# A spectral attention layer and a quantised feed-forward layer: three changes in the order of the work

## The edit

In the attention stage, the tensor engine's order becomes k, q and v projections, `cum`, inverse transform, `carry`; it was k and q projections, `cum`, v projection, `carry`, inverse transform. In the feed-forward stage, the statistics and the normalisation run two tiles ahead, not one, with a fifth buffer for the input tile; the first half of the input's quantisation stands ahead of the first product; the halves of the hidden tile's quantisation (`hquant_a`, `hquant_b`) stand apart, with products between some of them. The load of the input tile goes ahead of the transposes of the hidden tile, and the store is put ahead of the statistics.

```diff
-    NX = 4
+    NX = 5
@@ ffn_sync
-        for t in range(min(NX - 1, NT)):
+        for t in range(min(3, NT)):
             xload(t)
...
             if t + 1 < NT:
                 xT(t + 1)
+            if t + 3 < NT:
+                xload(t + 3)
             hT(t, 0)
             hT(t, 1)
             hT(t, 2)
-            if t + NX - 1 < NT:
-                xload(t + NX - 1)
@@ ffn_gpsimd
         stats2(0)
+        stats2(1)
         for t in range(NT):
-            if t + 1 < NT:
-                stats2(t + 1)
-            if t >= 1:
-                store(t - 1)
+            if t >= 2:
+                store(t - 2)
+            if t + 2 < NT:
+                stats2(t + 2)
+        store(NT - 2)
         store(NT - 1)
@@ ffn_scalar
         xnorm(0)
+        xnorm(1)
         for t in range(NT):
-            silu(t, 0)
-            if t + 1 < NT:
-                xnorm(t + 1)
-            for j in range(1, NJ):
+            for j in range(NJ):
                 silu(t, j)
+                if j == 2 and t + 2 < NT:
+                    xnorm(t + 2)
@@ ffn_vector
-        def hquant(t, m):
+        def hquant_a(t, m):
             o, w = SEC[m]
             n = 3 * t + m
             v.wait_ge(s_h, NJ * t + 2 * m + 2)
             if n >= 1:
                 v.wait_ge(s_hqz, 7 * n)
             quant_a(v, hf[m][:, 0:w], hbm, hsd, hiv, hn[:, 0:w], w, s_hqz, 7 * n)
+
+        def hquant_b(t, m):
+            o, w = SEC[m]
+            n = 3 * t + m
             if n >= 2:
...
+        xstats(1)
         for t in range(NT):
-            nxt = t + 1 < NT
-            if nxt:
-                xstats(t + 1)
+            if t >= 2:
+                tail(t - 2)
+            if t + 1 < NT:
+                xquant_a(t + 1)
             hmul(t, 0)
-            if nxt:
-                xquant_a(t + 1)
+            if t + 1 < NT:
+                xquant_b(t + 1)
             hmul(t, 1)
-            if nxt:
-                xquant_b(t + 1)
+            if t + 2 < NT:
+                xstats(t + 2)
             hmul(t, 2)
-            hquant(t, 0)
+            hquant_a(t, 0)
             hmul(t, 3)
+            hquant_b(t, 0)
             hmul(t, 4)
-            hquant(t, 1)
+            hquant_a(t, 1)
             hmul(t, 5)
-            hquant(t, 2)
-            if t >= 1:
-                tail(t - 1)
+            hquant_b(t, 1)
+            hquant_a(t, 2)
+            hquant_b(t, 2)
+        tail(NT - 2)
         tail(NT - 1)
@@ tensor
                 proj(i, "q", PSA[(4 * i + 1) % 3], s_q)
-            if 1 <= i <= NT:
-                cum(i - 1)
-            if i < NT:
                 if i >= 3:
                     pe.wait_ge(s_x2, i - 2)
                 proj(i, "v", PSA[(4 * i + 2) % 3], s_v)
             if 1 <= i <= NT:
-                carry(i - 1)
+                cum(i - 1)
             if i >= 2:
...
                 inverse(i - 2)
+            if 1 <= i <= NT:
+                carry(i - 1)
         ffn_tensor(pe)
```

## The program it belongs to

```python
def _L0_attn_ref(x, Wq, Wk, Wv):              # x is the layer norm of the input
    q, k, v = x @ Wq.T, x @ Wk.T, x @ Wv.T
    fk = rfft(k); fk = fk / (abs(fk) + EPS)
    fq = rfft(q); fq = fq / (abs(fq) + EPS)
    fv = rfft(v)
    fkv = cumsum(fk * fv, axis=-2)            # running sum over the sequence
    return x + irfft(fkv * conj(fq), n=D)

def _L0_ffn_ref(x, w_gate, w_up, w_down):     # x is the layer norm of the layer above
    # fp4_linear: both operands go through fp4_quant_dequant (blocks of 16, scale max/6)
    h = silu(fp4_linear(x, w_gate)) * fp4_linear(x, w_up)
    return fp4_linear(h, w_down)

x = x + _L0_attn_ref(_layernorm(x), Wq, Wk, Wv)
x = x + _L0_ffn_ref(_layernorm(x), w_gate, w_up, w_down)
```

## Where the time went without the edit

| what | us |
|---|---|
| time, median of 3 runs (3274.21 to 3284.44) | 3284.41 |
| the profiled execution's own time | 3278.92 |
| its span in the profile, slowest core | 3277.4 |
| PE (TensorE matmul) busy | 2974.9, 91% |
| DVE (VectorE) busy | 2570.4, 78% |
| ACT (ScalarE) busy | 979.2, 30% |
| POOL (GpSimd) busy | 670.9, 20% |

### Profiler output for the unedited kernel

The page is one execution under the profiler, slowest core; times in us unless marked ns, Lnnn a source line. Parts: engine busy times, 40 slices in busy tenths (PEclk is TensorE's granted clock), DMA queues, the critical chain, the costliest instruction groups (busy, mean ns, idle before and its releaser), DMA issues.

```text
span 3277.4 us, 44159 instructions; the slowest of 8 cores (3263.3 to 3277.4 us)
## 1 busy us (share of the span) xinstructions
PE 2974.9 (91%) x13688; PEld 1353.3 (41%) x13688; DVE 2570.4 (78%) x3778; ACT 979.2 (30%) x1059; POOL 670.9 (20%) x778
## 2 busy tenths in 40 slices
PE   7888899989998885999999999999999999999998
PEld 2333344334443332444444444444444444444443
DVE  4478788777877785888888888888888888888886
ACT  2455555565565651111111111111111111111110
POOL 0355554454455540000000000000000000000000
PEclk9999988998899997999999999999999999999999
DMA  7356666677766556222222222222222222322221
GB/s 219 87 139 141 145 144 143 158 155 140 152 152 153 137 128 204 66 69 60 69 72 60 69 70 59 72 66 63 71 63 67 69 60 71 70 60 69 70 60 52
DMA packets 571433, 325.38 MB, mean 99 GB/s; under 512 B 519104, under 2 KB 525248, under 8 KB 570816
## 3 DMA queue, kind: packets, MB, share of 16 engines
q1 hardware_dynamic: 551616, 253.34, 35.5%
q0 software_dynamic: 18432, 67.12, 5.5%
q10 hardware_dynamic: 1152, 2.10, 0.2%
HBM read 127.96 MB, written 78.64 MB: 63 GB/s over the span
## 4 chain that ended last, share of the span: by engine, by line
DVE 49%; issue 22%; PE 18%; ACT 4%; POOL 3%; DVEq 2%; DMA 1%; SPq 1%; POOLq 0%; ACTq 0%
PE psa L833 7%; DVE hn L223 7%; PE psa L869 7%; DVE hbm L215 6%; DVE hf L376 4%; DVE hiv L221 3%; ACT xf L327 2%; DVE hn L230 2%; DVE hn L228 2%; DVE xbm L215 2%; DVE xr L393 2%; DVE qbm L215 2%; PE psa L822 2%; DVE w L763 2%; DVE wx L764 1%
## 5 line engine op out<-in xcount | busy, mean ns | idle before, releaser
L433 PE MATMUL psa<-wgT,xqT 128*128 128x512 f16 (+1 forms) x3072 | 1103.9, 367 | 148.5 <-DVE hf L376 121.0
L436 PE MATMUL psa<-wuT_sb,xqT 128*128 128x512 f16 (+1 forms) x3072 | 1100.5, 367 | 0.0
L451 PE MATMUL psd<-wdT_sb,hqT 128*128 128x512 f16 x2816 | 619.7, 380 | 5.1 <-DMA hqT<-hq 5.1
L336 ACT ACTIVATE sil<-psa 128x512 f32<-128x512 f32 (+1 forms) x384 | 208.7, 557 | 1312.8 <-PE psa L436 1311.9
L433 PEld LDWEIGHTS psa<-wgT,xqT 128*128 128x128 f16 x3072 | 304.2, 99 | 497.0 <-issue 198.9
L436 PEld LDWEIGHTS psa<-wuT_sb,xqT 128*128 128x128 f16 x3072 | 304.2, 99 | 318.6 <-issue 21.0
L451 PEld LDWEIGHTS psd<-wdT_sb,hqT 128*128 128x128 f16 x2816 | 275.7, 98 | 325.4 <-issue 7.6
L312 POOL DMA_DIRECT2D out<-xr x64 | 40.2, 628 | 1800.4 <-DVE xr L393 1770.2
L376 DVE TENSOR_TENSOR hf<-sil,psa 128x512 f32<-128x512 f32 (+1 forms) x384 | 239.2, 637 | 26.3 <-ACT sil L336 25.5
L869 PE MATMUL psa<-a,wT 128*128 128x512 f16 x1024 | 253.9, 405 | 1.9 <-DMA wT<-w 1.9
L833 PE MATMUL psa<-g_v,xlnT 128*128 128x512 f16 x1024 | 249.3, 400 | 0.0
(11 more groups left out here) (81 smaller groups left out, 3245.0 us busy)
## 6 DMA issues: line engine op xcount, KB each, us to landing
x<-x SPq DMA_DIRECT2D x64, 512.0 KB, 6.6
x2spill<-x POOLq DMA_DIRECT2D x64, 512.0 KB, 5.8
xr<-x2spill SPq DMA_DIRECT2D x64, 512.0 KB, 3.2
out<-xr POOLq DMA_DIRECT2D x64, 512.0 KB, 3.0
qraw<-wg SPq DMA_DIRECT2D x22, 512.0 KB, 5.1
qraw<-wu SPq DMA_DIRECT2D x22, 512.0 KB, 6.1
qraw<-wd SPq DMA_DIRECT2D x16, 512.0 KB, 5.4
wuT<-qT SPq DMA_DIRECT2D x22, 256.0 KB, 2.9
```

What stands on the lines that cost most here:

```text
L336: s.activation(sil[n % 3][:, 0:w], PSA[n % 3][:, 0:w], ACT.Silu).then_inc(s_sil, 1)
L433: pe.matmul(PSA[n % 3][:, 0:w], xqT[r][:, kk, :], WgT[:, kk * DFF + o: kk * DFF + o + w], start=(kk == 0), stop=(kk == 7))
L436: mm = pe.matmul(PSA[n % 3][:, 512:512 + w], xqT[r][:, kk, :], WuT[:, kk * DFF + o: kk * DFF + o + w], start=(kk == 0), stop=(kk == 7))
L451: mm = pe.matmul(PSD[:, hh * 512:(hh + 1) * 512], hqT[r][:, gk, :], WdT[:, gk * D + hh * 512: gk * D + (hh + 1) * 512], start=(gk == 0), s ...
```

## On the chip

New time over old: 0.918, so faster.

The changed kernel took 3043.99 us (median of 4 runs) against 3282.82 us before; the ratio is 0.918, with an interval of 0.916 to 0.920. In two of the four executions (3323.66 and 3074.55 us) some cores ran at a lower granted clock; the ratio leaves them out, the median does not, and the span of the profiled execution, 3011.9 us against 3277.4, is the better figure for what the change is worth: 265.5 us.

What follows compares the result with a forecast made beforehand. The prediction took both stages as paced by a TensorE-VectorE loop, 17.4 us an attention tile and 31.0 us a feed-forward tile. Gains of 124 and 136 us, together 260, gave 3284 - 260 = 3024 us, range 2970 to 3090.

Steps and rivals of the forecast that it cites:

- the attention term: Attention stage: a tile falls from 17.4 to 15.4 us, 2.0 us in each of about 62 tiles, 124 us.
- the feed-forward term: Feed-forward stage: a tile falls from 31.0 to 28.8 us, 2.2 us less in 62 tiles, 136 us.
- The feed-forward stage: VectorE's wait goes, TensorE takes over at about 28.8 us a tile.: Feed-forward: earlier statistics remove VectorE's wait; VectorE would need 28.5 us, TensorE at most 29.1; 28.8 taken, 136 us gained.
- The attention stage: the inverse no longer waits for the products.: Attention: with the carry behind it, the inverse needs only the previous tile's data; VectorE's 2.6 us wait goes, leaving 14.8.
- Some new wait because the sum now stands behind v, hence 15.4 us.: Attention: the sum's first half behind the v projection likely brings a new wait, so 15.4 us a tile was taken.
- TensorE's granted clock of 0.90 in the attention stage would rise to 0.99 once the waits are gone.: Attention: TensorE, busy 16.4 us a tile at clock 0.90, would need 14.9 us at the feed-forward stage's 0.99.
- the fallback that the prediction named: Attention: if the granted clock stays at 0.90, the tile stays at 16.4 us and the time is about 3086 us.
- The way to end slower: VectorE waits for the sum through a v projection.: Attention: about 3.6 us waited a tile, feed-forward gain lost too, giving 3346 us; chance of ending slower 0.03.

## Afterwards

### Why the prediction was right, and which of its terms were off

The prediction was 3024 us, in 2970 to 3090, by 124 us from the attention stage and 136 us from the feed-forward stage. The time was 3044 us in the median (ratio 0.918), and the two stages gave 113.6 and 147.0 us in the profiled executions. The main cause is that two waits of VectorE are gone: 2.5 us in each feed-forward tile for the normalised input, and 2.6 us in each attention tile for an inverse transform that stood behind a carry. That the forecast sum of 260 us comes so near the 265.5 measured is partly luck: the attention term was too large, all the more as only about 105 of its 113.6 us are there at one clock, and the feed-forward term was 11 us too small.

- *The feed-forward stage: VectorE's wait goes, TensorE takes over at about 28.8 us a tile.* Right, and the tile is 28.51 us. A tile has 132 matmuls of 512 columns (counting two of 256 as one) and they start 0.2155 us apart: 28.45 us. The prediction took TensorE's busy time of before, 29.1 us a tile, as the upper bound and settled on 28.8, so it came out 0.3 us too high. Most of what the bound had too much is clock: 15 times in that stage the granted clock fell to 0.50 (1.2 GHz) right behind a pause of TensorE of 2.6 to 3.0 us, 51 us in all, in which matmuls of 512 columns start 0.427 us apart; that is 0.44 us a tile. In the changed kernel TensorE has no such pause there, and the clock stays at 1.00. The end of a pause and one such stretch in the kernel before (window, busy time of PE, PEld, DVE, ACT and POOL, then PEclk, DMA share, GB/s):
```profile
1503.00:1506.00 3.00, 0.77 (x4) 0.42 (x5) 2.74 (x5) 0.37 (x1) 0.00 (x0) 1.00 0.00 0
1506.60:1509.80 3.20, 3.20 (x9) 1.20 (x8) 2.99 (x5) 0.00 (x0) 0.00 (x0) 0.50 0.39 76
```
With the statistics two tiles ahead and VectorE's list otherwise as before the tile was 28.5 us; with the split halves alone it was 30.45, and 30.9 before. Of VectorE's changes the statistics are the whole of it; the fifth buffer and the new places of load and store came with them and were not tested apart. How the wait arose is seen in the rows: in the kernel before, the statistics start 4.8 us ahead of the quantiser that needs them, with work of GpSimd and ScalarE between and one product of VectorE to fill it; afterwards 21.7 us ahead. One tile of each, the kernel before first:
```profile
2301.25 0.69 DVE L353 BATCH_NORM_STATS2 st<-xr 128x6 f32<-128x512 f32 x1
...
2306.03 1.22 DVE L215 TENSOR_REDUCE xbm<-xf 128x64 f32<-128x1024 f32 x1 [2.53 <-ACT xf L327]
```
```profile
2226.77 0.69 DVE L355 BATCH_NORM_STATS2 st<-xr 128x6 f32<-128x512 f32 x1
...
2248.47 1.21 DVE L215 TENSOR_REDUCE xbm<-xf 128x64 f32<-128x1024 f32 x1
```
- *The attention stage: the inverse no longer waits for the products.* Right. The carry stood ahead of the inverse in TensorE's list and waited for VectorE's products; now it stands behind. With only the carry put back the wait returned, 3.5 us a tile, and the tile was 17.58 us at full clock. With the first half of the sum (`cum`) put back ahead of the v projection it was 14.92 us, against 15.34 in the changed kernel and 16.99 before, all at full clock. The whole gain comes from the order of carry and inverse; moving the sum behind v takes 0.4 us of it back. The term was too large, 2.0 us a tile against 1.65: the 17.4 us it started from held tiles at 0.81.
- *Some new wait because the sum now stands behind v, hence 15.4 us.* The size was right and the reason was not. At full clock VectorE does not wait for the sum; in every other tile, for long stretches, one of its multiplications lasts 2.8 to 3.4 us instead of 1.23 because GpSimd's addition started just before it. With GpSimd's addition held back the multiplication was 1.23 us throughout on a core at full clock, though the tile fell only to 15.23, because ScalarE's chain then came later; with the sum put back ahead of v it took 1.26 us at most.
- *TensorE's granted clock of 0.90 in the attention stage would rise to 0.99 once the waits are gone.* This step was misread. The 0.90 was in the main a mean over tiles of 16.99 us at 1.00, with idle time, and tiles of 17.86 us at 0.81, without any; a low clock beside a TensorE that is never idle is not the result of waits in that tile. In the changed kernel's profiled execution the clock was 1.00, but with the new attention order in other runs cores fell to 0.81 for long stretches, and there the tile was 17.86 us in the old order and in the new one. So the fallback that the prediction named, a tile of 16.4 us and 3086 us if the clock stayed low, was too good: 68 matmuls at 0.2626 us are 17.86 us, and at that clock the attention gain is nothing. That no core of the profiled execution had such a stretch is luck; a run with the feed-forward tile at 28.5 us and over half of its attention tiles at 0.81 took 3095.3 us.
- *The way to end slower: VectorE waits for the sum through a v projection.* That wait does occur, 3.47 us long, but it was seen only in tiles at 0.81, where TensorE is never idle and sets the time.

### What to carry to other kernels

When two engines pace each other, look for a short instruction that waits ahead of a long one that doesn't need the same data: the carry of 0.4 us held back an inverse of 3.5 us, and turning the two round was worth 2.1 us of a 17 us tile (2.2 with the sum behind v). A round trip through two other engines (here statistics, normalisation) wants to be started early enough: at 4.8 us ahead VectorE waited 2.5 us a tile for it, at 21.7 not at all; of three changes made to VectorE's list at once, that one can be all of the gain. And before a stage's mean clock is put into a sum, split the stage into windows: a mean of 0.90 was two kinds of tile with different limits.

### What the runs showed of the hardware

A granted clock of 0.81 for 100 us and more on end, with the matmuls 0.2626 us apart instead of 0.2155; of the two levels, 1.2 and 2.4 GHz, 0.81 of full speed is neither. It was seen in attention tiles of the kernel before and of every experiment on some of the cores, mostly both cores of a pair, and in the first feed-forward tiles of some runs, which then took 34.66 us (132 x 0.2626). The profiled execution of the changed kernel has none of it, though all eight cores keep TensorE busy through its whole feed-forward stage. Mostly TensorE was busy without a break, but with the carry put back ahead of the inverse it was at 0.81 while TensorE idled 2.7 us of a tile of 20.76. What sets it off was not tested.

A granted clock of 0.50 is another thing: in the feed-forward stage of the kernel before each of its 15 short stretches between 1400 and 3200 us follows a pause of TensorE of 2.6 to 3.0 us (most of the 58 pauses there are followed by none), and with the pauses gone in the changed kernel there is none.

GpSimd and VectorE shut each other out for whole instructions: a multiplication that starts 0.11 us behind GpSimd's addition ends 1.09 us after it and lasts 3.33 us; one that starts 0.93 us ahead of it lasts its usual 1.23 us. The Trainium skill says so on the page "SBUF — State Buffer", section "Who interferes with whom": a VectorE instruction with two SBUF inputs and a GpSimd instruction that reads SBUF contend, and whichever is first makes the other wait for all of it. These traces agree for VectorE; that GpSimd waits in its turn shows only as 2.51 us for its addition against 2.35.
